# Full-array products of a four-layer graph network written as four products of 32 columns

**Profiler page.** How to read it: one execution, slowest core, us unless ns; L and a number is a source line. 1 busy time by engine, 2 the same in 40 slices (tenths; PEclk the granted TensorE clock), 3 DMA queues, 4 the chain that set the end, 5 groups by cost and what they waited for, 6 DMA issues and landing times.

```text
span 4022.5 us, 80515 instructions
## 1 busy us (share of the span) xinstructions
PE 3876.7 (96%) x33702; PEld 2084.0 (52%) x33764; DVE 3180.3 (79%) x5923; ACT 2121.1 (53%) x3297; POOL 335.7 (8%) x464
## 2 busy tenths in 40 slices
PE   5799999999999999999999999999999999999996
PEld 2355555455555455555455555455555455555553
DVE  6687778887778887778887778887778877778854
ACT  3455555555555555555655555555555555555532
POOL 0001000001001001000001000001000001000000
PEclk9899999999999999999999999999999999999998
DMA  3112211111111112111112111112211022211011
GB/s 102 34 39 59 59 54 38 37 50 59 59 54 38 36 50 59 59 51 41 34 52 59 59 48 43 33 53 59 59 42 50 28 59 59 59 38 43 22 32 32
DMA packets 221609, 195.27 MB, mean 49 GB/s; under 512 B 145472, under 2 KB 180032, under 8 KB 220992
## 3 DMA queue, kind: packets, MB, share of 16 engines
q1 hardware_dynamic: 221248, 190.12, 16.4%
HBM read 138.95 MB, written 17.56 MB: 39 GB/s over the span
## 4 chain that ended last, share of the span: by engine, by line
PE 92%; DVE 3%; ACT 2%; DMA 2%; issue 1%; SPq 0%; POOL 0%; POOLq 0%; DVEq 0%; ACTq 0%
PE M L451 11%; PE M L462 11%; PE O L500 11%; PE S L384 7%; PE S L557 6%; PE M L473 6%; PE M L526 6%; PE O L397 6%; PE O L573 6%; PE O L515 6%; PE M L537 3%; PE M L441 3%; PE O L409 3%; PE M L428 3%; PE M L614 2%; PE O L585 2%
## 5 line engine op out<-in xcount | busy, mean ns | idle before, releaser
L656 ACT ACTIVATE PP<-S,reach 128x1024 f32<-128x1024 f32 x512 | 545.7, 1112 | 319.3 <-PE S L384 154.2
L944 DVE TENSOR_TENSOR PP<-PP,mT 128x1024 f32<-128x1024 f32 x512 | 607.3, 1218 | 40.8 <-ACT PP L656 39.7
L1080 DVE SCALAR_TENSOR_TENSOR PG<-g,tcg,mT 128x512 f32<-128x512 f32 x768 | 527.5, 746 | 113.3 <-DMA g<-t_rows 112.9
L451 PE MATMUL M<-hT,W 128*128 128x512 f32 x1024 | 458.1, 600 | 2.3 <-ACT hT L696 2.0
L462 PE MATMUL M<-W,H 128*128 128x256 f32 x2048 | 448.8, 378 | 0.0
L462 PEld LDWEIGHTS M<-W,H 128*128 128x128 f32 x2048 | 387.1, 189 | 70.2 <-issue 15.3
L776 ACT ACTIVATE PP<-S,sh 128x1024 f32<-128x1024 f32 x256 | 279.1, 1116 | 216.5 <-PE O L573 121.0
L500 PE MATMUL O<-PG,V 128*32 128x512 f32 x3072 | 372.7, 600 | 6.3 <-DVE PG L1080 6.3
L1191 POOL TENSOR_SCALAR ve<-mv 128x4 f32<-128x4 f32 x192 | 84.7, 441 | 3114.1 <-DVE mv L903 3106.6
L451 PEld LDWEIGHTS M<-hT,W 128*128 128x128 f32 x1024 | 190.0, 190 | 250.1 <-issue 221.8
L1111 DVE TENSOR_TENSOR PP<-PP,m 128x1024 f32<-128x1024 f32 x256 | 306.2, 1209 | 16.0 <-ACT PP L776 16.0
(11 more groups left out here) (134 smaller groups left out, 5580.2 us busy)
## 6 DMA issues: line engine op xcount, KB each, us to landing
g<-t_rows SPq DMA_DIRECT2D x128, 512.0 KB, 4.2
adj<-adj_in SPq DMA_DIRECT2D x32, 1024.0 KB, 5.8
x<-x_in SPq DMA_DIRECT2D x32, 512.0 KB, 3.8
z<-t_rows SPq DMA_DIRECT2D x64, 256.0 KB, 3.8
out<-x SPq DMA_DIRECT2D x32, 512.0 KB, 3.7
W<-w_in SPq DMA_DIRECT2D x1, 3200.0 KB, 12.6
mT<-z SPq DMA_TRANSPOSE x128, 2.6
m<-V SPq DMA_TRANSPOSE x128, 2.5
```

What stands on the lines that cost most here:

```text
L451: m = e.matmul(k.M[mm % 2][:, :], k.wv("W1")[:, kc, 128 * mm:128 * mm + 128], s.hT[:, kc, :], start=(kc == 0), stop=(kc == 1))
L656: e.activation(p[:, 2 * pair:2 * pair + 2, :], k.S[:, 2 * pair:2 * pair + 2, :], ACT.Exp, bias=k.reach[:, 7:8], scale=SC0).then_inc(k.e0.s ...
L944: e.tensor_tensor(p[:, 2 * pair:2 * pair + 2, :], p[:, 2 * pair:2 * pair + 2, :], s.mT[:, jt:jt + 1, :].to_broadcast([128, 2, N]), ALU.mul ...
L1080: e.scalar_tensor_tensor(out=p[:, u, :], in0=s.T[hh], scalar=s.tcg[:, 1, hh, jt:jt + 1], in1=s.mT[:, jt, :], op0=ALU.max, op1=ALU.mult).th ...
```

**Timings so far.**

- time, median of 3 runs: 4025.23 us (4022.84 to 4029.91)
- the profiled execution: 4024.32 us, span 4022.5 us
- mean granted TensorE clock: 0.991
- TensorE products (PE): busy 3876.7 us (96%), 33702 instructions
- TensorE weight loads (PEld): busy 2084.0 us (52%), 33764 instructions
- VectorE (DVE): busy 3180.3 us (79%)
- ScalarE (ACT): busy 2121.1 us (53%)
- GpSimd (POOL): busy 335.7 us (8%)
- chain that ended last: PE 92%, DVE 3%, ACT 2%, DMA 2%, issue 1%

**Reference program.**

```python
# layer 0: attention of 8 heads of 32 on the normed input itself, then a feed-forward part
normed = layer_norm(x, gamma1, beta1)                     # q = k = v = normed
attn = softmax(where(mask, q @ k.T * scale, -inf))
x = x + attn @ v
mlp = gelu(layer_norm(x, gamma2, beta2) @ W1 + b1) @ W2 + b2     # 256 -> 1024 -> 256
out = x + mlp
# layers 1 and 2: graph attention, 4 heads of 64
h = x @ W
e = leaky_relu(s_src[:, :, None] + s_dst[:, None, :], 0.2)       # s = h . a, per head
out = softmax(where(adj > 0, e, MASK)) @ h
# layer 3: attention of 4 heads of 64 with q, k, v and output products
q, k, v = x @ Wq + bq, x @ Wk + bk, x @ Wv + bv
attn = softmax(where(adj | eye, q @ k.T * scale, min_val))
out = relu((attn @ v) @ Wo + bo)
```

**Modification.** A helper `product` issues four products, each with 32 of the 128 stationary columns and 32 of the 128 output partitions, where one full-array product stood. It is used for feed-forward, projections, q, k, v, the output product, its bias product and the square sums. The transposes of the denominators (`bd`, `den3`) become products with the identity by the same helper. The transpose of the row values (`grow`) now has 32 output partitions where it had 16. All other transposes (`qt`, `tt`, `b2r`, `rd3`) and the scores stay as they are; so does the order of all steps.

```diff
--- before.py
+++ after.py
@@ -350,6 +350,11 @@
 class Pe(Steps):
 
 
+    def product(self, out, lhsT, rhs, start, stop):
+        for c in range(0, 128, 32):
+            m = self.e.matmul(out[c:c + 32], lhsT[:, c:c + 32], rhs, start=start, stop=stop)
+        return m
+
     @step
     def prep_b(self, b):
         e, k = self.e, self.k
@@ -415,7 +420,7 @@
         e, k, s = self.e, self.k, self.k.of(b)
         self.take("M1", k.dd[L].at(b, 0))
         self.wait_ge(*(k.god[L] if L else k.od0).at(b, 0))
-        e.transpose(k.M[1][:, 0:128], s.DT, k.ident[:, :]).then_inc(k.bd[L].sem, 1)
+        self.product(k.M[1][:, 0:128], s.DT, k.ident[:, :], start=True, stop=True).then_inc(k.bd[L].sem, 1)
 
     @step
     def b2r(self, b, L, pr):
@@ -448,7 +453,7 @@
         self.wait_ge(*k.hv[0].at(b, 1))
         self.take(f"M{mm % 2}", k.gelu.at(b, mm))
         for kc in range(2):
-            m = e.matmul(k.M[mm % 2][:, :], k.wv("W1")[:, kc, 128 * mm:128 * mm + 128], s.hT[:, kc, :],
+            m = self.product(k.M[mm % 2][:, :], k.wv("W1")[:, kc, 128 * mm:128 * mm + 128], s.hT[:, kc, :],
                          start=(kc == 0), stop=(kc == 1))
         m.then_inc(k.w1.sem, 1)
 
@@ -459,7 +464,7 @@
         self.take(f"M{t % 2}", k.w2a.at(b, t))
         for kk in range(8):
             self.wait_ge(*k.gelu.at(b, kk))
-            m = e.matmul(k.M[t % 2][:, 0:256], k.H[:, kk, 128 * t:128 * t + 128], w2[:, kk, :],
+            m = self.product(k.M[t % 2][:, 0:256], k.H[:, kk, 128 * t:128 * t + 128], w2[:, kk, :],
                          start=(kk == 0), stop=(kk == 7))
         m.then_inc(k.w2.sem, 1)
 
@@ -470,7 +475,7 @@
         self.wait_ge(k.wx_ready, 8)
         self.take(f"M{t % 2}", k.pjs[L].at(b, t))
         for kc in range(2):
-            m = e.matmul(k.M[t % 2][:, 0:264], s.hT[:, kc, 128 * t:128 * t + 128], k.wx[L][:, kc, :],
+            m = self.product(k.M[t % 2][:, 0:264], s.hT[:, kc, 128 * t:128 * t + 128], k.wx[L][:, kc, :],
                          start=(kc == 0), stop=(kc == 1))
         m.then_inc(k.pj[L].sem, 1)
 
@@ -480,7 +485,7 @@
         self.wait_ge(k.consts, NCONST)
         self.wait_ge(*k.gtc[L].at(b, 0))
         self.take("M0", k.spc[L].at(b, 0))
-        e.transpose(k.M[0][0:16, 0:128], s.tcg[:, 0, :, :].rearrange("p h t -> p (h t)"),
+        e.transpose(k.M[0][0:32, 0:128], s.tcg[:, 0:2, :, :].rearrange("p a h t -> p (a h t)"),
                     k.ident[:, :]).then_inc(k.srt[L].sem, 1)
 
     @step
@@ -523,7 +528,7 @@
         self.wait_ge(*k.hv[3].at(b, 1))
         self.take(f"M{mm}", k.qka.at(b, i))
         for kc in range(2):
-            m = e.matmul(k.M[mm][:, :], k.wv("Wk" if i > 1 else "Wq")[:, kc, 128 * mm:128 * mm + 128], s.hT[:, kc, :],
+            m = self.product(k.M[mm][:, :], k.wv("Wk" if i > 1 else "Wq")[:, kc, 128 * mm:128 * mm + 128], s.hT[:, kc, :],
                          start=(kc == 0), stop=(kc == 1))
         m.then_inc(k.qk.sem, 1)
 
@@ -534,7 +539,7 @@
         self.take(f"M{tp}", k.vva.at(b, tp))
         for t in (2 * tp, 2 * tp + 1):
             for kc in range(2):
-                m = e.matmul(k.M[tp][:, 256 * (t % 2):256 * (t % 2) + 256], s.hT[:, kc, 128 * t:128 * t + 128],
+                m = self.product(k.M[tp][:, 256 * (t % 2):256 * (t % 2) + 256], s.hT[:, kc, 128 * t:128 * t + 128],
                              k.wv("Wv")[:, kc, :], start=(kc == 0), stop=(kc == 1))
         m.then_inc(k.vp.sem, 1)
 
@@ -544,7 +549,7 @@
         self.wait_ge(*k.sqa.at(b, kk))
         for pr in range(2):
             self.take(f"M{pr}", k.mx3.at(b, 2 * kk + pr))
-            e.matmul(k.M[pr][:, :], k.onesb[:, :], s.sq[:, pr, :], start=True, stop=True).then_inc(k.sqm.sem, 1)
+            self.product(k.M[pr][:, :], k.onesb[:, :], s.sq[:, pr, :], start=True, stop=True).then_inc(k.sqm.sem, 1)
 
     @step
     def sc3(self, b, c, ju):
@@ -591,7 +596,7 @@
         e, k, s = self.e, self.k, self.k.of(b)
         self.take("M0", k.ds3.at(b, 0))
         self.wait_ge(*k.od3.at(b, 0))
-        e.transpose(k.M[0][:, 0:128], s.DT3, k.ident[:, :]).then_inc(k.den3.sem, 1)
+        self.product(k.M[0][:, 0:128], s.DT3, k.ident[:, :], start=True, stop=True).then_inc(k.den3.sem, 1)
 
     @step
     def rd3(self, b):
@@ -608,10 +613,10 @@
         self.take(f"M{tp}", k.woa.at(b, tp))
         self.wait_ge(k.b_ready, 1)
         for t in (2 * tp, 2 * tp + 1):
-            e.matmul(k.M[tp][:, 256 * (t % 2):256 * (t % 2) + 256], k.onesb[:, :], k.bias["bo"][:, :],
+            self.product(k.M[tp][:, 256 * (t % 2):256 * (t % 2) + 256], k.onesb[:, :], k.bias["bo"][:, :],
                      start=True, stop=False)
             for kc in range(2):
-                m = e.matmul(k.M[tp][:, 256 * (t % 2):256 * (t % 2) + 256], s.hT[:, kc, 128 * t:128 * t + 128],
+                m = self.product(k.M[tp][:, 256 * (t % 2):256 * (t % 2) + 256], s.hT[:, kc, 128 * t:128 * t + 128],
                              k.wv("Wo")[:, kc, :], start=False, stop=(kc == 1))
         m.then_inc(k.wo.sem, 1)
 
```

**Forecast.** TensorE was taken to bound the kernel. Net 0.8 us less for each of 32 batches gave 26 us less; with 3 us taken off for late results, the forecast was 4002 us, range 3965 to 4045.

**Effect.** Run time stayed within half a per cent, down by 0.26%.

The changed kernel takes 4013.69 us (median, 4011.38 to 4016.55) against 4023.94 us of the kernel before: the ratio is 0.9974, 95% interval [0.9965, 0.9983], which is 10 us or 0.26% less. The forecast was 4002 us, range 3965 to 4045: some 23 us less than before. The measured time lies inside that range, but the gain is less than half of the one forecast.

What follows compares the result with a forecast made beforehand.

Steps and rivals of the forecast that it cites:

- the length of TensorE's stream: Whole kernel: TensorE, busy for 96% of the span, sets the time; ScalarE and VectorE end only some 26 us of waits.
- the term for late results: Projections alternating two banks may wait, as the last tile starts 0.16 to 0.33 us late; 3 us taken off the gain.
- full and tiled products stream alike: In runs of products, quadrupling the instructions hardly changes streaming: 435 ns for four tiled against 447 ns full, 512 columns.
- The 447 ns: Time per full-array product of 512 columns, set beside 435 ns for four tiled ones.
- The borders between full and tiled products: Per batch, some ten vanish (1.4 us less); about four dearer ones add 0.5 us, two-pass denominator transposes 0.1 us.

**Why the predicted gain was too large.**

- The forecast took the time to be the length of TensorE's stream, since TensorE was busy for 96% of the span and the chain that ended last was 92% TensorE. This is the step that failed. The stream became 1.03 us per graph shorter, but a turn of the loop only 0.18 us (120.97 to 120.79 us), because TensorE now waits 0.85 us more. The chain became 83% TensorE and 9% VectorE, which points the same way but is no measure of it: with part of the waiting removed by one lighter VectorE step (4002.50 us) it still read 83% and 8%.
- The failed step shows in the sum as the term for late results: 3 us were taken off for waits for banks, and the waits are 0.85 us per graph, 27 us in all. The reason given, that the last of four tiles starts 0.16 to 0.33 us behind the first, is not what they come from: in a product of 512 columns it starts 0.02 us behind. In three places TensorE stands behind chains of VectorE and ScalarE that do not get shorter with it. In the kernel before, the attention output of layer 0 that waits now started 0.04 us behind the end of the masking it needs (mean over 23 graphs), and where it truly waits the products follow the masking by 0.05 us: there was no slack. The row transpose of layer 2 started 0.17 us behind the gelu that frees its bank, against 0.14 us where it truly waits: 0.02 us of slack. At the scores TensorE waited already. What is saved ahead of such a place beyond its slack becomes a wait in it.
- That full and tiled products stream alike was right. 256 tiled instructions of 256 columns took 13.87 us, 64 full ones 13.86 us; quadrupling the instructions cost nothing in a run of products. The 447 ns put down for a full product of 512 columns is busy time divided by the number of instructions; from start to start it is 429 ns, and so it is for four tiled ones.
- The borders between full and tiled products (about ten gone, four dearer, net 0.8 us per graph less) were right in kind and near in net size, the latter in part by luck: the steps at former borders are 2.05 us shorter and those at new borders or with a second pass 1.02 us longer, net 1.03 us per graph, 33 us in all, where the forecast had 1.4 and 0.6 us. The Trainium skill, page TensorEngine Tiling (Array Packing), section Key Properties, says that changing the tiling mode drains the engine. The trace agrees that the change costs, but unequally: 0.22 us from tiled to full products (0.11 us at the end of the tiled run and 0.10 us in the first full product) and 0.02 us from full to tiled.

The main cause of the small gain, then: the shortened stream of TensorE runs into VectorE. With VectorE's work cut by 12 us per graph in both kernels, the change is worth 24.5 us (4018.76 to 3994.30 us) instead of 10.3 us. With the third of layer 0's four VectorE additions halved, ahead of the masking that the attention output of layer 0 waits for, the changed kernel takes 4002.50 us (ratio to the kernel before 0.9942, against 0.9974 without the edit), and the kernel before hardly moves (0.9995, interval 0.9986 to 1.0004). The rest of the waiting has been located but not all of it removed by a run of its own: 0.30 us per graph at the row transpose, at the end of three VectorE operations of 1.2 us, a table load and a gelu, which went with the lighter VectorE; and 0.12 us at the scores, where two exponentials of ScalarE take the time from one use of the score banks to the next (3.52 us in both kernels), which stayed. With the row transpose put behind the next denominator step, both kernels lost some 16 us (4032.30 and 4042.45 us): the wait moved, and a new one for the same bank came in. The Trainium skill, page TensorEngine Tiling (Array Packing), section PSUM Bottleneck, warns that tiles speed up TensorE and not the reading of PSUM. Here the tiles did not speed up TensorE's products, and at the largest wait, 0.43 us per graph, what came last was the masking at the end of VectorE's queue, in which the maxima read from PSUM take 1.28 of 5.8 us.

Looking back, the trace of the kernel before showed this. In a turn of the loop the masking ended at 2094.89 us and the output step that reads it started at 2094.91 us: the products listed no idle time there, and no slack was left either. The row of their weight loads listed the masking as what they had waited for, 0.42 us. The forecast read "no wait" as "room".

**What to carry to other kernels.**

A shorter stream on the bounding engine is worth only the slack of the engines that it hands over to. Before adding up what is saved, look at each handing-over in the timeline for the time between the end of the producer and the start of the consumer, and compare it with the same time where the consumer truly waits (0.05 us at the output step and 0.14 us at the transpose here). Where the two are nearly equal, though the consumer is not said to wait, a saving ahead of it is lost unless the producer is sped up as well. Where products of different array shapes alternate every few steps, one shape for all is worth about 0.24 us for each tiled run between full ones here, but transposes that stay full bring some of the borders back.

**What was not expected of the hardware.**

- Four column tiles run at one product's pace: in the feed-forward steps the four instructions of a 512-column product start 7 ns apart, then the next four 409 ns later, 429 ns for four as for one full instruction.
- The border has a direction: 0.22 us from tiled to full, 0.02 us from full to tiled products.
- A transpose with 32 output partitions (`128*32` in the records) behind tiled products still pays 0.11 us, as full ones do: in the changed kernel with VectorE's work cut, the feed-forward product ahead of the row transpose of layer 2 takes 1.83 us to it where others take 1.72 us, with its bank free 0.9 us before. So the narrow shape alone did not save that border; which other property of the transpose makes it was not tried.
